# Asking earlier, and piece by piece, whether the gated weights have low halves

**Trace summary.** The page is one execution under the profiler, slowest core; times in us unless marked ns, Lnnn a source line. Parts: engine busy times, 40 slices in busy tenths (PEclk is TensorE's granted clock), DMA queues, the critical chain, the costliest instruction groups (busy, mean ns, idle before and its releaser), DMA issues.

```text
span 1542.6 us, 20891 instructions
## 1 busy us (share of the span) xinstructions
PE 1442.0 (93%) x6996; PEld 1163.5 (75%) x6996; DVE 1014.9 (66%) x2044; ACT 799.4 (52%) x1550; POOL 740.5 (48%) x1002
## 2 busy tenths in 40 slices
PE   4999999988999999999999985798999999999996
PEld 3888788766787878787878774676788888888874
DVE  5888779768898989898988884454342423424333
ACT  4666656558868686868687772222121222213211
POOL 4788646645446464646465462222324333233331
PEclk9999999999999999999999997899999999999998
DMA  7465023131002020202010202321011010010100
GB/s 204 138 164 137 21 97 109 73 106 42 27 15 82 15 82 15 83 14 83 15 55 14 103 3 88 101 82 48 13 44 55 0 54 27 27 54 0 55 28 28
DMA packets 48763, 92.67 MB, mean 60 GB/s; under 512 B 3232, under 2 KB 4256, under 8 KB 48672
## 3 DMA queue, kind: packets, MB, share of 16 engines
q1 hardware_dynamic: 44976, 84.17, 16.3%
q0 software_dynamic: 3696, 7.34, 2.9%
HBM read 62.14 MB, written 25.17 MB: 57 GB/s over the span
## 4 chain that ended last, share of the span: by engine, by line
PE 77%; DVE 13%; issue 3%; POOL 3%; ACT 2%; DMA 2%; SPq 0%; POOLq 0%; DVEq 0%; ACTq 0%
PE f_inner L57 23%; PE context L1667 13%; PE f_down L2093 9%; PE context L57 7%; PE turned L1702 6%; PE score L57 6%; PE score L851 4%; PE context L1730 2%; PE context L1728 2%; DVE g_ptl L1579 2%; DVE g_neg_max L1563 2%; PE turned L57 1%; DVE f_wl L2017 1%; DVE g_q L1497 1%; PE f_inner L2065 1%
## 5 line engine op out<-in xcount | busy, mean ns | idle before, releaser
L1270 POOL TENSOR_SCALAR g_prob<-g_prob,g_inv_sum 128x512 f32<-128x512 f32 x256 | 178.7, 699 | 265.4 <-DVE g_inv_sum L1568 264.7
L57 PE MATMUL f_inner<-f_xth,f_wh 128*128 128x512 f32 x704 | 281.9, 400 | 16.0 <-DVE f_wl L2017 12.5
L57 PE MATMUL f_inner<-f_xtl,f_wh 128*128 128x512 f32 x704 | 280.0, 398 | 0.0
L1927 ACT ACTIVATE f_silu<-f_inner,f_inner_scale 128x512 f32<-128x512 f32 x88 | 60.7, 690 | 414.6 <-PE f_inner L57 414.6
L1986 DVE SCALAR_TENSOR_TENSOR f_hidden<-f_inner,f_inner_scale,f_silu 128x512 f32<-128x512 f32 x88 | 66.0, 750 | 315.0 <-PE f_inner L57 315.0
L1875 POOL TENSOR_TENSOR f_hl<-f_hidden,f_hh 128x512 fp32r<-128x512 f32 x88 | 128.1, 1456 | 295.9 <-DVE f_hh L1992 295.9
L1391 ACT ACTIVATE g_prob<-score,g_neg_max 128x512 f32<-128x512 f32 x256 | 177.4, 693 | 116.9 <-DVE g_neg_max L1563 113.8
L1563 DVE TENSOR_REDUCE g_neg_max<-score 128x1 f32<-128x512 f32 x256 | 175.1, 684 | 56.1 <-PE score L57 54.8
L1579 DVE TENSOR_TENSOR g_ptl<-turned,g_pth 128x512 fp32r<-128x512 f32 x256 | 173.9, 679 | 21.2 <-ACT g_pth L1438 16.4
L57 PEld LDWEIGHTS f_inner<-f_xth,f_wh 128*128 128x128 f32 x704 | 133.5, 190 | 55.0 <-DVE f_wl L2017 17.3
L1702 PE MATMUL turned<-identity,g_prob 128*128 128x128 f32 x1024 | 155.5, 275 | 13.7 <-DVE g_ptl L1579 13.3
(11 more groups left out here) (232 smaller groups left out, 3280.4 us busy)
## 6 DMA issues: line engine op xcount, KB each, us to landing
xt<-x_t SPq DMA_DIRECT2D x16, 512.0 KB, 6.2
x_mixed<-x_resident SPq DMA_DIRECT2D x8, 1024.0 KB, 4.3
x_pair<-x_mixed SPq DMA_DIRECT2D x8, 1024.0 KB, 7.8
g_res<-x_mixed SPq DMA_DIRECT2D x8, 1024.0 KB, 6.7
x_attended<-g_res SPq DMA_DIRECT2D x8, 1024.0 KB, 4.8
x_pair<-x_attended SPq DMA_DIRECT2D x8, 1024.0 KB, 5.6
x_resident<-x SPq DMA_DIRECT2D x7, 1024.0 KB, 11.3
factor_sum<-factors POOLq DMA_DIRECT2D x7, 1024.0 KB, 11.0
```

Of the source, the lines that this page charges most:

```text
L57: last = nc.tensor.matmul(out, lhsT, rhs, start=(n == 0), stop=(n == len(pairs) - 1))
L1270: nc.gpsimd.tensor_scalar(prob[:, at, :], prob[:, at, :], inv_sum[:, at:at + 1], 1.0, ALU.mult, ALU.mult).then_inc(prob_ready, 1)
```

**Old kernel.**

| | before |
|---|---|
| median of 3 runs | 1543.74 us (1542.36 to 1545.45) |
| profiled execution | 1544.43 us, span 1542.6 us |
| TensorE busy | 1442.0 us, 93% |
| VectorE busy | 1014.9 us, 66% |
| ScalarE busy | 799.4 us, 52% |
| GpSimd busy | 740.5 us, 48% |

**Computes.**

```python
def _L1_ffn_setup():
    HIDDEN = 512
    INTER = 1408
    def _ternary(key, shape):
        return jax.random.randint(key, shape, -1, 2).astype(jnp.float32)
    ...
def _L1_ffn_ref(x, gate_w, up_w, down_w, gate_s, up_s, down_s):
    b, s, h = x.shape
    xf = x.reshape(b * s, h)
    g = jnp.einsum('th,ih->ti', xf, gate_w) * gate_s
    u = jnp.einsum('th,ih->ti', xf, up_w) * up_s
    hdn = jax.nn.silu(g) * u
    out = jnp.einsum('ti,hi->th', hdn, down_w) * down_s
    return out.reshape(b, s, -1)
x = L0_attn_x
x = x + _layernorm(_L0_attn_ref(_layernorm(x, axis=-1)), axis=-1)
x = x + _layernorm(_L0_ffn_ref(_layernorm(x, axis=-1), L0_ffn_factors, L0_ffn_bias), axis=-1)
x = x + _layernorm(_L1_attn_ref(_layernorm(x, axis=-1), L1_attn_norm_scale, ...), axis=-1)
x = x + _layernorm(_L1_ffn_ref(_layernorm(x, axis=-1), L1_ffn_gate_w, ...), axis=-1)
```

**Change tried.** The question whether any weight has a low half is asked another way and earlier. The 33 pieces of 128 x 512 weights (11 tiles x gate, up, down) are fetched one at a time in the second stage (8 pieces) and in every batch of the third (3 in each of the first seven, 4 in the last), and VectorE takes the largest of their low 16 bits. In the last batch of the third stage the 33 columns become one, are turned into a row by a transfer, and become one number. TensorE reads it before the fourth stage, and all eight batches stand behind the branch. In the first batch without low halves, TensorE waits for f_wh and not for f_wl; VectorE still makes f_wl but no longer takes its maximum. The weights are still fetched again, as before, in the fourth stage.

```diff
--- before.py
+++ after.py
@@ -27,6 +27,7 @@
 F32 = mybir.dt.float32
 F32R = mybir.dt.float32r
 I32 = mybir.dt.int32
+U16 = mybir.dt.uint16
 ALU = mybir.AluOpType
 ACT = mybir.ActivationFunctionType
 AX = mybir.AxisListType.X
@@ -268,9 +269,15 @@
             sp.dma_start(bias_rows[:, :], bias.partition_broadcast(P)).then_inc(bias_loaded, 16)
             sp.wait_ge(ctx_ready, B * T)
             fetch(sp, "start")
+            for n in range(T):
+                fetch_piece(s, sp, n)
             for b in range(B - 1):
                 sp.wait_ge(m_added, (b + 1) * T)
                 sp.dma_start(rows_of(x_out, b), s.x[:, b * T:(b + 1) * T, :]).then_inc(stored[b], 16)
+                if b == 3:
+                    sp.wait_ge(s.piece_read, T)
+                    for n in range(T, BY_MAP):
+                        fetch_piece(s, sp, n)
                 if b == 1:
                     sp.wait_ge(stored[0], 16)
                     fetch(sp, "stored")
@@ -813,6 +820,8 @@
                         key_value_weights_lo(2 + t)
                     mixed_of(b - 1, t)
                     map_tile_output_stats(b - 1, t)
+                    if t < MAP_PIECES[b]:
+                        read_piece(nc, s, dve, sum(MAP_PIECES[:b]) + t)
                 map_output_stats(b - 1)
                 if b == 3:
                     attention_features()
@@ -976,6 +985,12 @@
 SHARE, SHARE_AT_END, SHARE_BESIDE_OUT = 8, 7, 3
 
 LAST_MAP = (0, 1, 2, 3)
+
+PIECES = 3 * IT
+MAP_PIECES = (0, 0, 2, 2, 0, 0, 2, 2)
+STEP_PIECES = [(20, 28, 30)] * (B - 1) + [(5, 8, 14, 20)]
+assert sum(MAP_PIECES) + sum(len(steps) for steps in STEP_PIECES) == PIECES
+LOW_COLUMN, LOW_COUNT = 24, 28
 OUTPUT_WEIGHTS = (14, 16, 18, 20)
 
 
@@ -1063,6 +1078,43 @@
     return not drain and (not last or name in OWN)
 
 
+BY_MAP = sum(MAP_PIECES)
+
+
+def first_piece(b):
+
+    return BY_MAP + sum(len(steps) for steps in STEP_PIECES[:b])
+
+
+def piece_place(s, n):
+
+    if n < BY_MAP:
+        return s.x_pair[:, 1, n % T, :]
+    return s.g.h[:, (n - BY_MAP) % 2, :]
+
+
+def piece_slot(n):
+
+    return n % T if n < BY_MAP else T + (n - BY_MAP) % 2
+
+
+def piece_count(n):
+
+    return (n // T + 1) * 16 if n < BY_MAP else ((n - BY_MAP) // 2 + 1) * 16
+
+
+def fetch_piece(s, sp, n):
+
+    sp.dma_start(piece_place(s, n), s.gated_weights[n % 3][n // 3, :, :]).then_inc(s.piece_loaded[piece_slot(n)], 16)
+
+
+def read_piece(nc, s, dve, n):
+
+    dve.wait_ge(s.piece_loaded[piece_slot(n)], piece_count(n))
+    low_halves = piece_place(s, n).bitcast(U16).rearrange("p (n two) -> p n two", two=2)[:, :, 0]
+    nc.vector.reduce_max(s.g.bits[:, n:n + 1], low_halves, AX).then_inc(s.piece_read, 1)
+
+
 def attention_fetch(nc, s, stack, norm_scale, split_scale, wq_t, wk_t, wv_t, wo_t, x_in):
 
 
@@ -1074,6 +1126,9 @@
     s.out_sum = sb("out_sum", [P, T, N])
     s.feature = sb("feature", [P, 4, T])
     s.raw_k, s.raw_v = blocks_of(s.out_sum[:, 0, :]), blocks_of(s.out_sum[:, 1, :])
+    s.piece_loaded = [s.stack.enter_context(nc.semaphore(f"f1_piece_loaded{i}")) for i in range(T + 2)]
+    s.piece_read, s.lo_step, s.lo_turned = [
+        s.stack.enter_context(nc.semaphore("f1_" + name)) for name in ("piece_read", "lo_step", "lo_turned")]
     s.w_loaded = s.stack.enter_context(nc.semaphore("a1_w_loaded"))
     s.x_first_loaded = s.stack.enter_context(nc.semaphore("a1_x_first_loaded"))
 
@@ -1115,10 +1170,11 @@
     g.var, g.power, g.exponents = sb("var", [P, 2, T]), sb("power", [P, 2, T]), sb("exponents", [P, 2, T])
     g.shift = sb("shift", [P, T])
     g.kept = sb("kept", [P, 2, 2, T])
-    g.rms, g.inv_rms = sb("rms", [P, T]), sb("inv_rms", [P, T])
+    g.rms, g.inv_rms = s.rms, sb("inv_rms", [P, T])
     g.hs, g.hshift = sb("hs", [P, T]), sb("hshift", [P, T])
     g.obn, g.omv = sb("obn", [P, T, 6]), sb("omv", [P, T, 2])
     g.ove, g.ors, g.oshift = sb("ove", [P, T]), sb("ors", [P, T]), sb("oshift", [P, T])
+    g.bits = sb("bits", [P, PIECES])
     g.neg_max, g.row_sum, g.inv_sum = sb("neg_max", [P, 4]), sb("row_sum", [P, 4]), sb("inv_sum", [P, 4])
 
     def sem(name):
@@ -1144,6 +1200,7 @@
         v_lo_part, xn, v_turned = own.v_lo_part, own.xn, own.v_turned
         x, prob, total, out_sum, feature = s.x_pair, s.prob, s.total, s.out_sum, s.feature
         bn, mv = norm_in.bn, norm_in.mv
+        lo_row = h[0:1, 0, 0:P]
 
         var, power, exponents = own.var, own.power, own.exponents
         shift, kept, rms, inv_rms, hs, hshift = own.shift, own.kept, own.rms, own.inv_rms, own.hs, own.hshift
@@ -1188,6 +1245,7 @@
                     sp.dma_start(x[:, p, :, :], rows_of(x_in, b)).then_inc(x_loaded[p], 16)
 
                 if first:
+                    sp.wait_ge(s.piece_read, BY_MAP)
                     load_x(1, 1)
                 if b < B - 2:
                     sp.wait_ge(h_ready, (b + 1) * T)
@@ -1204,8 +1262,23 @@
                     if last:
                         sp.wait_ge(h_ready, B * T)
                         fetch(sp)
-                if not last:
+                n = first_piece(b)
+                if last:
+                    sp.wait_ge(s.piece_read, n)
+                    fetch_piece(s, sp, n)
+                    fetch_piece(s, sp, n + 1)
+                    for at in (n, n + 1):
+                        sp.wait_ge(s.piece_read, at + 1)
+                        fetch_piece(s, sp, at + 2)
+                    sp.wait_ge(s.lo_step, 1)
+                    sp.dma_start(lo_row, s.lo_column).then_inc(s.lo_turned, 16)
+                else:
+                    sp.wait_ge(side_ready, side_use(b, "h3") + 1)
+                    fetch_piece(s, sp, n)
+                    fetch_piece(s, sp, n + 1)
                     repeat_k(b, p)
+                    sp.wait_ge(s.piece_read, n + 1)
+                    fetch_piece(s, sp, n + 2)
                 if not first:
                     store(b - 1)
 
@@ -1359,6 +1432,8 @@
 
                 if t == 0:
                     act.wait_ge(scales, b + 1)
+                    if b > 1:
+                        act.wait_ge(s.piece_read, first_piece(b - 1))
                 nc.scalar.activation(h[:, t % 2, :], x[:, p, t, :], ACT.Identity, bias=hshift[:, t:t + 1],
                                      scale=hs[:, t:t + 1]).then_inc(h_ready, 1)
 
@@ -1540,6 +1615,16 @@
             def mixed_of(t):
                 rest.mixed_of(B - 1, t)
                 rest.tile_output_stats(B - 1, t)
+
+            def low_column():
+                dve.wait_ge(s.piece_read, PIECES)
+                nc.vector.reduce_max(s.lo_column, own.bits[:, :], AX).then_inc(s.lo_step, 1)
+
+            def low_count():
+                dve.wait_ge(s.lo_turned, 16)
+                nc.vector.reduce_max(s.lo_most, lo_row, AX).then_inc(s.lo_step, 1)
+                dve.wait_ge(s.lo_step, 2)
+                nc.vector.tensor_scalar(s.lo_counts, s.lo_most, 0.0, None, ALU.is_gt).then_inc(s.lo_step, 1)
 
             dve.sem_inc(total_ready, 2)
             dve.wait_ge(s.mixed_stored[4], 16)
@@ -1591,6 +1676,12 @@
                         hi_of_output(b, m)
                     if at - UNITS == u and not first:
                         hi_of_output(b - 1, m)
+                if not drain and u in STEP_PIECES[b]:
+                    read_piece(nc, s, dve, first_piece(b) + STEP_PIECES[b].index(u))
+                if last and not drain and u == LOW_COLUMN:
+                    low_column()
+                if last and not drain and u == LOW_COUNT:
+                    low_count()
                 for t in range(T):
                     if first and u == FIRST_STATS[t]:
                         stats_of(1, 1, t)
@@ -1798,8 +1889,6 @@
         hh, hl = sb("hh", [P, 2, N], F32R), sb("hl", [P, 2, N], F32R)
         y = sb("y", [P, T, N])
 
-        lo_max, lo_column, lo_row = sb("lo_max", [P, IT]), sb("lo_column", [P, 1]), sb("lo_row", [1, P])
-        lo_most, lo_counts = sb("lo_most", [1, 1]), sb("lo_counts", [1, 1], I32)
         bn, mv, ve, rs, shift = norm_in.bn, norm_in.mv, norm_in.ve, norm_in.rs, norm_in.shift
         obn, omv = sb("obn", [P, T, 6]), sb("omv", [P, T, 2])
         ove, ors, oshift = sb("ove", [P, T]), sb("ors", [P, T]), sb("oshift", [P, T])
@@ -1820,7 +1909,6 @@
             sem("y_ready"), sem("own_obn"), sem("ostats"), sem("opool"), sem("oscales"))
         normed, added = sem("normed"), sem("added")
         last_added = sem("last_added")
-        lo_step, lo_turned = sem("lo_step"), sem("lo_turned")
 
         block = ctx.enter_context(nc.Block())
 
@@ -1841,8 +1929,6 @@
                     sp.dma_start(raw[i % 2][:, j, :], src[i, :, :]).then_inc(raw_loaded[i % 2], 16)
             sp.wait_ge(wl_ready, IT)
             sp.dma_start(x[:, 1, :, :], rows_of(x_in, 1)).then_inc(x_loaded[1], 16)
-            sp.wait_ge(lo_step, 2)
-            sp.dma_start(lo_row[:, :], lo_column[:, :]).then_inc(lo_turned, 16)
 
             def store(b, p):
                 sp.wait_ge(added, (b + 2) * T)
@@ -2016,14 +2102,6 @@
```

(32 more changed lines are left out.)

**After the run.** The edit saved 2.6% of the run time.

The changed kernel took 1504.74 us (median of 4 runs, 1500.94 to 1506.75) against 1544.03 us before (median of 4, 1542.36 to 1545.45). The ratio is 0.974, 95% interval 0.9726 to 0.9754: 39.3 us less. The profiled execution of the changed kernel is the fastest of its four, 1500.94 us with a span of 1499.1 us; its trace therefore shows 43.5 us less than the trace before, some 4 us more than the medians do.

The account below looks back on a forecast made before the run. TensorE was taken to bound the fourth stage's first batch. Tiles 36 us, start 2 and branch 1.5, less about 4 for x, net about 36; about 3 lost to added reads: 1510 us, 8 in 10 between 1502 and 1520.

Parts of the forecast that it names:

- The main cause: Fourth stage's first batch: 132 products with low halves f_wl, 0.23 us each, 30.4 us of work, leave TensorE, which bounds it.
- the tiles: Fourth stage's first batch: each of ten tiles falls from 9.2 to 5.6 us, giving 36 us.
- the start: Start of the fourth stage's first batch: TensorE begins on f_wh instead of f_wl, about 2 us sooner.
- the next batch's x: Before the second batch's turns: x loads only after the last f_wl, so TensorE's idle time of 4.39 us grows by about 4.
- the branch: Its 3.44 us gap moves to the front, under the wait for the first weights; a loop's entry stays; about 1.5 us gained.
- The 3 us put down to the stages before: Stages before the fourth: 33 added reductions, 22 us of VectorE, mostly fit its idle time; about 3 us reach TensorE.
- a round of the buffers: Fourth stage's first batch: two tiles' weight transfer, copy and f_wl need some 9 us against 11 us of TensorE.
- The reductions of f_wl: Fourth stage's first batch: the 1.75 us reductions are skipped.
- The strongest way to the other side: Third stage: each read delays score maxima by over 1 us, late res stores likewise; 40 us in all, 1547 us; no separate chance.

**Why the prediction was right.**

The time, 1504.7 us, lies within the range of 1502 to 1520 us and 5 us below the likeliest 1510; the forecast was 34 us less, and it became 39.3. The main cause was right, and two sizes were too small: the tiles, the start and the next batch's x together were put at 34 us and are 37.8 in the traces, and the branch was put at 1.5 us and is 4.9 (3.3 at the seam and 1.6 behind it). Another 1.7 us at that seam go with the last tile's down products, which the sum over ten tiles left out. The 3 us put down to the stages before are about 4.

**The main cause: TensorE bounded the first batch of the fourth stage, and 132 products with zero low halves, with the wait for those halves, left it.** Right. With the products and their wait for the low halves (f_wl) put back in the changed kernel it took 1544.4 us, against 1543.2 us before the change: all of the gain went. (The branch in front still saved time there, but its trace begins the fourth stage at 963.06 us and the one before the change at 957.49 us, which uses it up.) With the wait alone put back it took 1520.2 us. So of 39.6 us, 15.5 belong to TensorE no longer waiting for VectorE's f_wl, and 24.2 to the products. Taking the products alone out of the kernel before gave 19.0 us, although they are 132 x 0.23 = 30.4 us of work: four of the twelve in a tile lay beside f_wl being made, and without them TensorE idled 1.17 us a tile for it. The same step is thus 24.2 us in one kernel and 19.0 in the other. Of the 5 us between, the traces show 3.4 in the first two tiles, which took 9.39 and 9.78 us with the products out of the kernel before, longer at 1.2 GHz, and 8.77 and 6.97 us in the changed kernel with the wait.

**A tile falls from 9.2 to 5.6 us, 36 us over ten tiles.** Confirmed in size: ten tiles took 91.8 us and take 56.2, 35.6 us less; 8.90 to 5.58 us each in the steady part, with the rest of the difference in the first tiles. From the first product to the next batch's turns it was 104.86 us and is 69.69, or 35.2 us less, in which the added idle time is already contained. The weights' transfers kept up, as forecast: no tile but the first waited for the rounded weights. (The prediction gave a round of the buffers some 9 us; its own figures, 3.8 + 1.47 + 1.75, make 7.0, and both are under the 11 us of two tiles.) The reductions of f_wl, which it counted as skipped, gave nothing: without them, but with the products and the wait, a tile took 8.91 us, and with them 8.90.

**The start comes 2 us sooner.** From the first batch's turns to its first product it was 968.63 - 957.49 = 11.14 us and is 966.91 - 958.42 = 8.49: 2.65 us.

**The next batch's x gives back about 4 us.** Right in kind: the idle time before the turns grew by 7.15 - 4.39 = 2.8 us, as x still loads into the buffer that the last low half frees (its transfer is issued at 1025.02 us, as f_wl ends, and at 1060.40 us before the change).

**Moving the branch gains 1.5 us, as 3.44 us of gap go and a loop's entry stays.** Too small. The loop's entry costs nothing that shows: in the changed kernel it lies between the last down product at 1041.46 us and the next product at 1041.71 us. With everything of the first batch as before but the branch in front, the stretch from the second batch's turns to its first product took 6.78 us, against 10.09 with the branch in it: 3.3 us. After the 3.44 us gap the kernel before also made eight products at 1.2 GHz, 0.43 us apart where they are 0.23 apart at 2.4; the rest of the kernel, from that product to the end, took 459.0 us before and 457.4 in the changed kernel, 1.6 us less. So the branch in the kernel before cost some 5 us in all.

A branch behind the first batch of the changed kernel cost only 2.0 us in the trace (3.1 in the medians, with overlapping intervals of the ratios), and the clock held. The branch instruction itself is as long there (3.8 us) as in the kernel before (3.5 us), and the read of the number takes 0.5 us in both. What differs is how early it starts: before the change it waited for a number that was ready at 1078.9 us, 1.2 us before the last down product ended; there the number was long ready, and 2.5 of the 3.8 us passed beside the down products. In front of the first batch it ran from 961.4 to 965.2 us, under the wait for the first rounded weights, as forecast. The Trainium skill (Runtime: NRT & Kernel Launch, section on instruction fetch mechanics) says that a taken branch to code outside the fetched window stalls until it is fetched. The traces agree as far as they go: in the kernel before and in the one with the branch behind the first batch, one transfer of instructions of 0.02 MB falls within the branch, but whose instructions it carries isn't recorded.

**33 reads on VectorE let about 3 us through to TensorE.** About right for the change as a whole, less for the reads alone. The last score maximum of the third stage starts at 926.7 to 926.8 us in the four traces with the reads and at 923.2 and 922.5 us in the two that ask the question after the first batch, as before: 3.5 to 4.3 us later. Without the reads and their fetches it is 925.1 us, 1.7 us earlier, and the kernel took 1502.9 us, 1.9 less, within the intervals. So less than half of the loss can be put down to the reads, and that from one trace. Their 22 us of work (0.67 us each, as estimated) fit into VectorE's idle time, although that is 60 - 53.33 = 6.7 us in 60 and not the 8 of the prediction. The strongest way to the other side, in which each read delays what is behind it and gives 40 us back, did not happen.

What stays open is the other 2 us: the third stage begins later with the change (first score maximum at 322.1 to 324.1 us, 320.5 and 320.2 in the two kernels that ask after the first batch), also without the reads (322.1). That run keeps the waits of the transfer queue for the count of pieces read; whether they are the cause wasn't tried. And the runs of the changed kernel spread over 6 us; the last section shows one place of it.

**What to carry to other kernels.**

Take work out of the engine that bounds a stage, and look in the same step for what that work was covering: here the products alone gave 19 us, and waiting for the rounded weights instead of the low halves another 15.5. A test of the data that decides which code runs belongs where the engine that does it has idle time (33 reductions, 22 us of VectorE, cost about 2 us, and the change as a whole about 4 us ahead of the fourth stage), and early enough that the batch which used to run before the answer can profit from it. Put the branch where its engine idles anyway, and have its number ready early: the branch took 3.4 to 3.9 us wherever it stood. At a seam where the number came last it cost 3.3 us and a fall of the clock behind it; with the number ready, 2.0 us; under another wait, nothing that shows.

**What the runs showed of the hardware.**

The end of the third stage takes a different time from trace to trace, with TensorE's clock. Windows of the changed kernel (PEclk is the third column from the right, the granted clock as a share of 2.4 GHz):

```profile
935.00:940.00 5.00, 1.70 (x8) 1.12 (x7) 3.54 (x7) 0.58 (x1) 2.39 (x3) 1.00 0.41 156
940.00:945.00 5.00, 5.00 (x23) 4.13 (x22) 2.01 (x7) 0.00 (x0) 1.95 (x5) 1.00 0.00 0
```

and of the changed kernel waiting for f_wl in the fourth stage, whose third stage has the same instructions:

```profile
935.00:940.00 5.00, 2.11 (x8) 1.43 (x8) 2.74 (x6) 0.58 (x1) 0.69 (x1) 0.98 0.50 192
940.00:945.00 5.00, 4.28 (x10) 3.43 (x11) 2.00 (x7) 0.00 (x0) 3.64 (x7) 0.50 0.00 0
```

In both, TensorE idles 3.3 us before the last output products; then one makes 23 products in 5 us at 2.4 GHz, and the other starts at 940.73 us and makes 10 in 4.3 us at 1.2 GHz. From the last score maximum to the fourth stage's turns it is 958.42 - 926.8 = 31.6 us in the first, 962.94 - 926.7 = 36.2 us in the second, where the clock had also fallen once before (0.70 from 930 to 935 us), and 957.49 - 923.2 = 34.3 us before the change, where it fell in front of the output products too. The other four traces have 31.7, 33.7, 34.3 and 36.3 us. So 2.7 us of the 43.5 us between the two traces are this. The Trainium skill (TensorE: Matmul & The Clock Gate, section "What's actually happening") describes the clock as one that is halved by default and released by activity, with the moment differing between runs of one kernel; the traces agree in that the same products got either clock after the same idle time. A comparison of two single traces can thus be more than 4 us out in this kernel, with the instructions of this stretch unchanged.

A maximum over 512 16-bit values read at every second place took 0.67 us on VectorE, no less than the 0.68 us of 512 float32 values from a score bank.
